# Moving preparation work of a fused scan and expert kernel to later units, and adding constant products to TensorE's waits

## What was changed

It changes only the order and the place of work, plus some products whose results nobody reads.

- No expert weights are loaded ahead of the rows of B and C; from unit 4 on one expert's weights are loaded in each unit, before in every second one.
- For half 1, the softplus (`soft`), the running sums with the restart ratios (`sums`) and the store of the rows of B and C (`store_rows`, split off `steps`) go from before unit 4 to units 6, 7 and 4.
- The guards (`guards` on GpSimd; their ScalarE part is now called `mods`) go from unit 2 to units 9 and 8; the bias rows to units 10, 12 (`brows`) and 14; `XG` from unit 12's to unit 14's chunk.
- The first group's inverse exponentials come in three pieces instead of two, all behind the exponentials of unit 2; those of the second group in units 1 to 3 instead of 0 to 3. `prod 1` goes behind the scan of unit 2.
- The carried state is stored without its restart ratio, which is applied when half 1 is seeded.
- At the end of half 0 VectorE's `norm2` goes ahead of `d` of unit 22, and ScalarE's exponential for the gates (`mid4`) ahead of the tanh of the first two experts (`act1`).
- `warm`: 6 + 6 products with the identity at the end of half 0, and 5 at the end of half 1.

```diff
--- before.py
+++ after.py
@@ -51,7 +51,7 @@
 SRING = 4
 GRING = 4
 WE_B1, WE_B11 = WE - 2 * MH, WE - MH
-EARLY_W = 4
+EARLY_W = 0
 DEDICATED, LOWS = 4, [0, 1, 2, 3, 6]
 GPE = 2
 NBIAS, LOW = NE * MH, 64
@@ -91,7 +91,7 @@
             out += [("ysum", (step - 1, j)) for j in share(SIZES[(step - 1) % NG], k)]
         return out
 
-    def unit(u, beside=(), experts=None, late=()):
+    def unit(u, beside=(), experts=None, late=(), before_d=()):
         step, k = divmod(u, KC)
         x = experts
         out = []
@@ -102,12 +102,12 @@
                 out += [("hid", x)] + [("h11", x + 1)] * (x + 1 < NE)
             out += [("seed", u)]
         if u > 1:
-            out += [("prod", 0)] * (u == 2) + [("prod", u - 1), ("wc", u)]
+            out += [("prod", 0 if u == 2 else u - 1), ("wc", u)]
         out += sums(u)
         if x is not None:
             out += [("second", x)]
         if u >= HALF:
-            out += [("d", u)]
+            out += list(before_d) + [("d", u)]
         ahead = u + (2 if u < HALF - 1 else 1)
         if ahead < NU and u != HALF - 2:
             out += [("exp", ahead)]
@@ -123,8 +123,11 @@
         if k == KC - 1:
             out += [("load_c", step + CRING - 1)] * (CRING <= step + CRING - 1 < STEPS)
         if step + 1 < STEPS:
-            out += [("inv", (step + 1, j)) for j in share(SIZES[(step + 1) % NG], k)]
+            n = SIZES[(step + 1) % NG]
+            out += [("inv", (step + 1, j)) for j in (share(n, k) if step else range(n * max(k - 1, 0) // (KC - 1), n * k // (KC - 1)))]
         out += [("scan", u)]
+        if u == 2:
+            out += [("prod", 1)]
         if k == KC - 1 and u < HALF:
             out += [("save", u)]
         return out + list(late)
@@ -143,18 +146,19 @@
         e, wait = divmod(x - NE, 2)
         return out + [("lo", DEDICATED + LOWS[-1] + e)] * (wait == 0 and e < NE - DEDICATED - LOWS[-1])
 
-    items = [("exp", 0), ("ub", 0), ("steps", 1), ("exp", 1), ("ratios", 0), ("inv0", 0)]
+    items = [("exp", 0), ("ub", 0), ("steps", 1), ("exp", 1), ("ratios", 0)]
     w = EARLY_W
     for u in range(HALF):
-        beside = {0: [("inv0", 1)], 1: [("soft", 1)], 3: [("sums", 1), ("load_bias", 0)], 2: [("guards", 0)],
-                  8: [("bias", 0)], 11: [("bias_low", 0)], 16: [("res", 0)]}.get(u, [])
-        if u >= 4 and u % 2 == 0 and w < NE:
+        beside = {0: [("inv0", 0), ("inv0", 1)], 1: [("inv0", 2)], 4: [("store_rows", 1), ("load_bias", 0)], 6: [("soft", 1)],
+                  7: [("sums", 1)], 8: [("mods", 0)], 9: [("guards", 0)], 10: [("bias", 0)], 12: [("brows", 0)],
+                  14: [("bias_low", 0)], 16: [("res", 0)]}.get(u, [])
+        if u >= 4 and w < NE:
             beside = beside + [("load_w", w)]
             w += 1
         items += unit(u, beside)
     first = [([], [("gate_y", 0), ("mid0", 0)]),
-             ([("mid1", 0)], [("mid2", 0)]),
-             ([("norm2", 0), ("mid3", 0)] + h1(0) + h1(1), [("mid4", 0)]),
+             ([("warm", 6), ("mid1", 0)], [("mid2", 0), ("warm", 6)]),
+             ([("mid3", 0), ("h1", 0), ("h1", 1)], [("mid4", 0), ("act1", 0), ("act1", 1)]),
              ([("mid5", 0)], [("h11", 0)] + q(0) + q(1) + h1(2) + h1(3) + [("gate_rows", 0)])]
     x, split = 0, 0
     for u in range(HALF, NU):
@@ -162,7 +166,7 @@
         weights = [("load_w", w)] if w < NE else []
         w += len(weights)
         if v < len(first):
-            items += unit(u, weights + first[v][0], None, first[v][1])
+            items += unit(u, weights + first[v][0], None, first[v][1], [("norm2", 0)] * (v == 2))
         else:
             beside = list(weights)
             if v >= 8 and v % 3 == 0 and split < DEDICATED:
@@ -170,13 +174,15 @@
                 split += 1
             items += unit(u, beside, x)
             x += 1
-    items += [("prod", NU - 1), ("res", 1), ("ysum_last", NU - 1), ("gate_y", 1)]
+    items += [("res", 1), ("prod", NU - 1), ("ysum_last", NU - 1), ("gate_y", 1)]
     rest = [[("hid", y)] + [("h11", y + 1)] * (y + 1 < NE) + [("second", y)] for y in range(x, NE)]
     mids = [[("mid0", 1)], [("mid1", 1)], [("mid2", 1)], [("norm2", 1), ("mid3", 1)]]
     for j, m in enumerate(mids):
         items += m
         if rest:
             items += rest.pop(0)
+            if not rest:
+                items += [("warm", 5)]
         if j < 3:
             items += [("hi", e) for e in range(DEDICATED + 5 * j, min(DEDICATED + 5 * j + 5, NE))]
         items += [("lo", e) for e in range(DEDICATED + LOWS[j], DEDICATED + LOWS[j + 1])]
@@ -280,6 +286,7 @@
         H2_PS = [F[1], EB[1][:, 0:512]]
         LG_PS = [F[2], EB[0][:, 512:1024]]
         GT_PS = [F[2], EB[1][:, 0:512]]
+        WARM_PS = F[2][:, 0:TB]
         YACC = [YSA[:, TB:2 * TB], EB[1][:, 512:512 + TB]]
 
         def eb(u):
@@ -332,7 +339,7 @@
 
         def inverses_before(step):
 
-            return SIZES[0] + sum(SIZES[j % NG] for j in range(step))
+            return 2 * SIZES[0] + sum(SIZES[j % NG] for j in range(step))
 
         def segs(t, n):
             return t[:, 0:n * SEG].rearrange("p (n e) -> p n e", e=SEG)
@@ -392,7 +399,7 @@
                 elif what == "load_c":
                     sp.wait_ge(s("ysum_done"), i - CRING + 1)
                     rows(i, N, Ct[i % CRING]).then_inc(c_loaded[i % CRING], 16)
-                elif what == "steps":
+                elif what == "store_rows":
                     store_rows(i)
                 elif what == "load_w":
                     load_w(i)
@@ -447,13 +454,13 @@
                     u = U[:, b * TB + k * CHUNK:b * TB + (k + 1) * CHUNK]
                     gp.tensor_tensor(r, r, u.unsqueeze(1).broadcast_to([P, n, CHUNK]), ALU.mult
                                      ).then_inc(s("ub_done"), 1)
-                    if i == 12:
+                    if i == 14:
                         own.wait()
                         gp.tensor_tensor(tiles(XG[:, :]), tiles(X[:, :]), gbias[:, :].unsqueeze(1).broadcast_to([P, TT, D]),
                                          ALU.add).then_inc(s("xg_done"), 1)
                 elif what == "wc":
                     step, k, b, n0, n = where(i)
-                    pool.wait_ge(s("inv_done"), inverses_before(step + 1) if i else SIZES[0])
+                    pool.wait_ge(s("inv_done"), (i + 1) * SIZES[0] if i < 2 else inverses_before(step + 1))
                     pool.wait_ge(c_loaded[step % CRING], 16 * (step // CRING + 1))
                     r = chunk(Ct[step % CRING], n, k)
                     gp.tensor_tensor(r, r, chunk(IV[step % IRING], n, k), ALU.mult).then_inc(s("wc_done"), 1)
@@ -656,7 +663,7 @@
                             last = mm(O_PS[i][:, e * TB:(e + 1) * TB], ident[0:E, e:e + 1].broadcast_to([E, P]),
                                       gT[i][:, :], start=True, stop=True)
                         last.then_inc(s("gr_ps"), 1)
-                elif what == "bias":
+                elif what == "brows":
                     pe.wait_ge(s("bcols_ready"), 6)
                     pe.wait_ge(s("modb_ready"), 2)
                     for layer in range(2):
@@ -684,6 +691,9 @@
                     first_layer(h11_bank(i), i, H).then_inc(s("h11_ps"), 1)
                 elif what == "second":
                     second(i)
+                elif what == "warm":
+                    for _ in range(i):
+                        mm(WARM_PS, ident, blk(hbT, 1), start=True, stop=True)
 
 
         @block.scalar
@@ -749,7 +759,7 @@
                                  scale=absA[:, n0 + j:n0 + j + 1])
                     last.then_inc(s("exp_done"), 1)
                 elif what == "inv0":
-                    r = slice(0, CHUNK) if i == 0 else slice(CHUNK, TB)
+                    r = [slice(0, CHUNK), slice(CHUNK, 2 * CHUNK), slice(2 * CHUNK, TB)][i]
                     for j in range(SIZES[0]):
                         A(IV[0][:, j * TB + r.start:j * TB + r.stop], CC[:, r], ACT.Exp, scale=negA[:, j:j + 1]
                           ).then_inc(s("inv_done"), 1)
@@ -765,7 +775,7 @@
                       scale=negA[:, FIRST[g] + j:FIRST[g] + j + 1]).then_inc(s("inv_done"), 1)
                 elif what == "soft":
                     soft(i)
-                elif what == "guards":
+                elif what == "mods":
                     act.wait_ge(s("modr_ps"), 1)
                     A(gab[:, :], MODR_PS[:, 0:2 * D], ACT.Identity).then_inc(s("gab_in"), 1)
                     A(mag[:, :], MODR_PS[:, 0:2 * D], ACT.Abs).then_inc(s("gab_in"), 1)
@@ -943,13 +953,14 @@
                     dve.wait_ge(s("exp_done"), i + 1)
                     to = segs(eb(i), n)[:, :, 0]
                     if k:
-                        if k == 1 and step % NG == 0:
-                            dve.wait_ge(s("r_ready"), b + 1)
+                        if i == 1:
+                            dve.wait_ge(s("r_ready"), 1)
                         own.wait()
```

(9 more changed lines are left out.)

## The computation

```python
def step(state, inp):
    x_t, dt_t, B_t, C_t = inp
    A_bar = jnp.exp(dt_t[:, :, None] * A[None])
    B_bar = dt_t[:, :, None] * B_t[:, None, :]
    state = jnp.clip(state * A_bar + B_bar * x_t[:, :, None], -10.0, 10.0)
    return (state, jnp.einsum('bn,bdn->bd', C_t, state))
...
mod = (_silu(L0_c) @ L0_wmod).reshape(L0_c.shape[0], 6, 1, -1)
sa, ca, ga, sb, cb, gb = (mod[:, j] for j in range(6))
ga = (2 * (ga >= 0) - 1) * jnp.maximum(jnp.abs(ga), 0.25)   # the "guards"
gb = (2 * (gb >= 0) - 1) * jnp.maximum(jnp.abs(gb), 0.25)
h = _layernorm(x) * (1 + ca) + sa
x = x + ga * state_space_layer(h)
h = _layernorm(x) * (1 + cb) + sb
# experts, for each e of 16, and a shared one
logits = h @ Wg; gates = softmax over the top 2
y = y + ((silu(h @ W1[e] + b1[e]) * (h @ W11[e] + b11[e])) @ W2[e] + b2[e]) * gates[:, e, None]
x = x + gb * (y + z)
```

## Where the time went without the edit

| | us |
|---|---|
| time, median of 3 runs | 261.72 (260.75 to 262.25) |
| profiled execution, its own time | 262.5 |
| its span on the slowest core, core 7 | 260.3 |
| spans of the cores | 254.2 to 260.3 |
| mean granted TensorE clock, core 7 | 0.819 of full speed |

### One profiled run, no edit

One profiled execution on the slowest core, in us unless ns is written; L12 is line 12 of the kernel. 1 busy time (PEld: TensorE's weight loads), 2 busy tenths in 40 slices (PEclk: granted clock), 3 DMA queues, 4 the chain that ended last, 5 costly groups with the idle time before them and its releaser, 6 DMA issues.

```text
span 260.3 us, 3645 instructions; the slowest of 8 cores (254.2 to 260.3 us)
## 1 busy us (share of the span) xinstructions
PE 179.4 (69%) x1022; PEld 155.4 (60%) x1022; DVE 195.5 (75%) x371; ACT 155.9 (60%) x438; POOL 141.6 (54%) x145
## 2 busy tenths in 40 slices
PE   0784000708070998074989899999999499999993
PEld 0543000506060897062978687888998389999993
DVE  2467591999999994977779999999995883445442
ACT  2368894887877855426396796769345753333330
POOL 5100649929692933430287769796972103466651
PEclk9999555666657555557899999999999959999998
DMA  6917994892863703990154542410000001232200
GB/s 128 282 72 150 211 291 167 247 263 102 184 183 118 266 0 116 242 367 5 24 168 136 132 152 40 142 44 20 20 4 0 0 0 60 66 58 61 52 19 20
DMA packets 13684, 30.01 MB, mean 115 GB/s; under 512 B 3632, under 2 KB 8416, under 8 KB 13664
## 3 DMA queue, kind: packets, MB, share of 16 engines
q1 hardware_dynamic: 12624, 28.78, 39.1%
q10 hardware_dynamic: 1040, 1.01, 1.5%
HBM read 29.35 MB, written 0.43 MB: 114 GB/s over the span
## 4 chain that ended last, share of the span: by engine, by line
PE 31%; DVE 20%; issue 16%; POOL 15%; DMA 11%; ACT 3%; SPq 1%; ACTq 1%; POOLq 1%; DVEq 0%
PE y_sum L555 10%; DVE e L967 8%; PE f L581 8%; POOL S L500 8%; DMA Ct<-bc_rows 8%; PE f L578 3%; POOL Bt L448 3%; POOL Ct L459 3%; DMA wmod_sb<-in_wmod 2%; PE y_sum L598 2%; DVE HID L1059 2%; ACT e L748 2%; DVE DD L961 1%; DVE f L967 1%; SPq L372 1%
## 5 line engine op out<-in xcount | busy, mean ns | idle before, releaser
L555 PE MATMUL y_sum<-Ct,y_order 128*128 128x256 f32 (+1 forms) x200 | 50.8, 417 | 46.8 <-DVE Ct L979 46.8
L748 ACT ACTIVATE e<-CC,absA 128x128 f32<-128x128 f32 x217 | 65.7, 354 | 22.8 <-DVE Ct L979 19.7
L555 PEld LDWEIGHTS y_sum<-Ct,y_order 128*128 128x128 f32 x200 | 40.9, 255 | 53.0 <-DVE Ct L979 24.4
L967 DVE TENSOR_TENSOR_SCAN e<-DD,e 128x774 f32<-128x774 f32 (+1 forms) x34 | 63.6, 1870 | 0.2
L500 POOL TENSOR_TENSOR S<-S,GR 128x512 f32<-128x512 f32 x32 | 43.1, 1346 | 34.3 <-ACT S L822 27.1
L459 POOL TENSOR_TENSOR Ct<-Ct,IV 128x384 f32<-128x384 f32 (+1 forms) x40 | 42.1, 1054 | 31.5 <-ACT IV L764 29.1
L448 POOL TENSOR_TENSOR Bt<-Bt,U 128x384 f32<-128x384 f32 (+1 forms) x39 | 41.1, 1055 | 17.7 <-DMA Bt<-bc_rows 17.7
L581 PE MATMUL f<-h2T,WE 128*128 128x256 f32 x144 | 39.8, 401 | 0.0
L822 ACT ACTIVATE S<-f,WE 128x256 f32<-128x256 f32 x36 | 15.1, 471 | 24.0 <-PE f L575 23.9
L581 PEld LDWEIGHTS f<-h2T,WE 128*128 128x128 f32 x144 | 26.3, 204 | 2.4
L764 ACT ACTIVATE IV<-CC,negA 128x256 f32<-128x256 f32 x58 | 26.6, 497 | 0.5 <-ACT gT L800 0.5
(11 more groups left out here) (187 smaller groups left out, 302.1 us busy)
## 6 DMA issues: line engine op xcount, KB each, us to landing
WE<-in_wexp SPq DMA_DIRECT2D x18, 386.0 KB, 8.4
Bt<-bc_rows SPq DMA_DIRECT2D x6, 768.0 KB, 6.1
Ct<-bc_rows SPq DMA_DIRECT2D x6, 768.0 KB, 6.2
Bt<-bc_rows SPq DMA_DIRECT2D x4, 896.0 KB, 13.1
Ct<-bc_rows SPq DMA_DIRECT2D x4, 896.0 KB, 15.6
GR<-gate_rows SPq DMA_DIRECT2D x26, 128.0 KB, 3.0
GR<-gate_rows ACTq DMA_DIRECT2D x4, 128.0 KB, 5.1
cs<-in_consts SPq DMA_DIRECT2D x1, 336.0 KB, 5.9
```

Of the source, the lines that this page charges most:

```text
L555: last = mm(YSA[:, cols], y_order[:, :], Ct[step % CRING][:, j * TB + cols.start:j * TB + cols.stop], start=first and j == 0, stop=False, ...
L748: last = A(eb(i)[:, j * SEG + 1:(j + 1) * SEG].rearrange("p (t w) -> p t w", w=2), c, ACT.Exp, scale=absA[:, n0 + j:n0 + j + 1])
L967: own(V.tensor_tensor_scan(e, DD[i % 2][:, 0:n * SEG], e, 0.0, ALU.subtract, ALU.min))
```

## Forecast, written ahead of the run

VectorE was taken to bound both halves, by its scans in half 0, except in three stretches; gains there of 1.5 + 3 + 1.8 = 6.3 us would bring 261.7 to 255.4 us, range 251.0 to 260.0.

## On the chip

The kernel now needs 0.58% less time.

| | before | after |
|---|---|---|
| median, 20 runs each, us | 261.03 | 258.72 |
| ratio of the times | | 0.9942 (95%: 0.9917 to 0.9967) |
| span of the slowest core in the profiled execution, us | 260.3 (core 7) | 256.8 (core 2) |
| mean granted TensorE clock of that core | 0.819 | 0.841 |

The change makes the kernel 0.6% faster, 1.5 us of 261 (0.9 to 2.2 us by the interval). Every ratio here is one of means over the runs in which no die ran slower at a lower granted clock (two runs after, 270.9 and 273.7 us, did). The plain medians lie 2.3 us apart. The forecast was 6.3 us. The direction and the range held; the size did not.

The account below looks back on a forecast made before the run.

Parts of the forecast that it names:

- Start: Before unit 4: VectorE waits of 2.44 and 2.82 us mostly go, some comes back through late inverses and guards; net 1.5 us gained.
- End of half 0: Gates' exponential wait (1.58 us) and slow expert products (1.16 us), with quicker transposes, logits and earlier gate store: 3 us gained.
- The term for the exponential: End of half 0: the gates' exponential stood behind two tanh, which cost VectorE 1.58 us.
- The term for the clock: End of half 0: constant products fit the idle 103.4 to 111.3, later ones at the higher clock; slow expert products cost 1.16 us.
- End of half 1: 24 products ahead of the gates' transposes, kept at clock 1.00, take 2.6 us less; VectorE's gate chain leaves about 1.8 us.
- when the clock comes back: TensorE's clock came back only 4 to 5 us into dense work.
- The strongest other side: Late inverses and guards starve VectorE in half 0 by 4 us more, constant products delay transposes 3.5 us: 263 us; slower 0.06.

## Afterwards

### Why the prediction was wrong about the size

The main cause of the measured gain is the order of one small instruction. At the end of half 0 ScalarE computed the gates' exponential, 0.23 us of work, behind the tanh of two experts (and two inverse exponentials, 0.89 us, that stood behind the tanh), and the tanh waited for products at TensorE's lower clock. VectorE stood idle 1.58 us for it. With the exponential ahead of the tanh, the stretch from the logits to the gates fell from 6.54 to 4.96 us on the mean of 8 cores. That edit alone in the old kernel gave a ratio of 0.9927 (0.9887 to 0.9966), no worse than the whole change's 0.9942 (0.9917 to 0.9967). The rest of the change gave and took about the same on top of it. It is not worth nothing without the new order: with the old order put back in the new kernel the ratio was 0.9962 (0.9927 to 0.9997), as the constant products then make the tanh wait less. Two steps of the forecast failed: that the waits taken out of the start would stay out, and that the constant products would have TensorE at the higher clock when the experts' products start.

- **Start, forecast 1.5 us, measured none.** The step was: waits of 5.3 us go, some of that comes back through late inverse exponentials, 1 us through the guards in their new place, and the sums of half 1, 1.9 us of VectorE, only move. The waits did not go as far as that. From the first scan to that of unit 5 the kernel got 3.9 us shorter, but 1.8 us of this is VectorE's work that moved and took 1.92 us in its new place; VectorE's idle time in the stretch fell by 2.1 us, from 8.9 to 6.7. Guards and bias rows took back 1.45 us, and TensorE's sums at the end of half 0 another 0.86 us, which the forecast didn't have. With half 0's rearrangement alone the kernel took 0.9975 of the old time (0.9938 to 1.0013). A small misreading: GpSimd was back on the chunks of C at 42.43, not first at 43.38 with the one of B.
- **Why the start gave only 3.9 us.** ScalarE is the limit up to unit 5. On core 2 of the new kernel it was busy 23.0 us of the 26 between 20 and 46 us of the span; on the four cores where the second scan follows the first at once, 19.7 of the 20.8 us from the first scan to that of unit 5 (20.8 of 25.0 on such cores of the old kernel). With the third piece of inverses put ahead of unit 3's exponentials, VectorE's wait in unit 3 fell from 3.40 to 1.30 us and that in unit 5 rose from 0.75 to 2.54 us. The order within ScalarE mostly chooses where VectorE waits: on the mean of 8 cores unit 5's scan came 0.5 us sooner. The forecast blamed the order and did not count ScalarE's work.
- **The missed term, TensorE's sums.** Their products start from a low clock, and the stage takes 13.7 us on a core where the clock comes up early and stays, up to 17.3 us where it stays at 0.50. In the two kernels with the old start 9 of 16 cores had 13.67 or 13.68 us, their shortest; in the six with the new start 7 of 48 had theirs, 14.03 to 14.06 us. The means of the stage are 14.4 and 15.0 to 16.1 us. Of the difference 0.37 us is a wait of VectorE that moved here (below). The rest goes with the clock. That the new rhythm of the units causes the lower clock is likely from the counts and was not tried by itself.
- **End of half 0, forecast 3 us, measured 1.5 us.** The term for the exponential (1.58 us) was right. The term for the clock was not. The 12 constant products fit the wait without delaying the transposes, and behind them the clock stood at 1.00 on all eight cores, as forecast. But TensorE then waited for the norm and the logits, and on seven of eight cores the first expert's products ran at 0.50 again (1.87 to 1.91 us for four passes, 1.03 us on the eighth); behind the gates they were slow on all eight. The first hidden product came 4.50 us behind the gates, not sooner than the 4.21 us before. On four cores it was 4.90 to 4.98 us: there ScalarE, held up by the slow tanh, copied the transposed gates 1.95 to 2.02 us behind the gates' product, where it was 1.26 us before, and so gave back part of the 1.58 us. Without these products the stretch from half 0's gated sum to the first hidden product took 0.48 us more. The products and the new order also partly replace each other: that stretch took 22.6 us with neither, 21.6 us with either one alone in the rearranged kernel, and 21.1 us with both.
- **End of half 1, forecast 1.8 us, measured 0.5 us or less.** The step was: 24 products of half 1 stand ahead of the gates' transposes, at 1.00 they take 2.6 us less, and VectorE's own chain to the gates leaves 1.8 us of that. The clock still fell to 0.50 in every core, only later, and for a shorter time than before on six of the eight. The stretch from the logits to the gates takes 3.66 to 3.67 us with or without the five constant products, since it is a row of VectorE's own small instructions, and the gates' transposes came 14.25 us behind half 1's gated sum on the mean, where it was 14.83. From half 1's gated sum to VectorE's last instruction the old kernel took 59.4 us, the one after 58.9 us, and the one with half 0's rearrangement alone, which has none of these products, 59.1 us. Nor did the higher clock pay on the one core that had it there: on core 4 of the new kernel the 24 products ran at 1.00 and the transposes came at 13.51 us, but the clock fell behind them, and the whole stretch took 59.6 us, the longest of the eight. As to when the clock comes back, forecast as 4 to 5 us into dense work: on core 7 of the old kernel it was 4.8 us behind the experts' first product at the end of half 0, and 5.7 us behind the first of the 24 products of half 1.
- **The strongest other side** (starved half 0, held up transposes, 263 us) did not come. The transposes were not held up; the starving was real but smaller than what was won ahead of it.

The Trainium skill, "TensorE: Matmul & The Clock Gate", section "What's actually happening", says that the throttled state is the default and that activity releases it. For the waits in the middle of this kernel the trace agrees: 0.50 in the waits, 1.00 within the constant products, 0.50 again after the next waits. At the start of the span the PEclk row shows 1.0 from the first slice on, but the passes there were slow. In the kernel before, core 7, passes of one form (instructions of tile XS, first in the window 18.2:19.2, then in 19.5:20) took:

```profile
L539 PE MATMUL f<-XS,cs x6: 314/421/422, 18.1 to 19.1; 128*128 128x64 f32 x6
L539 PE MATMUL f<-XS,cs x6: 275/275/311, 19.3 to 19.9; 128*128 128x64 f32 x6
```

Up to 19.3 us they started every 0.21 us, behind that every 0.11 us. So here too TensorE started at the lower clock. The trace's first record of the clock is at 19.4 us on this core; the 1.0 in the row's first three slices stands where there is none.

### What to carry to other kernels

When a wait is taken away, add up the busy time of every engine between the two ends of that stretch, and ask which engine's work fills it: here ScalarE's 23 us in 26, so that moving GpSimd's and VectorE's work out won 2.1 us of idle time where 5.3 us of waits had stood. Look for a short instruction that the critical engine needs and that stands in order behind long ones that wait for others; moving it cost nothing here and by itself gave as much as the whole change. Products that only raise the clock are worth what they leave at the moment the critical products start, so read the granted clock of that window and not that of the wait that they fill.

### What was not expected of the hardware

A wait of VectorE moved between halves without any term of the change asking for it. In the kernel before, core 0, it is in unit 27, and in the kernel after, core 0, in unit 17:

```profile
135.97 0.62 DVE L979 TENSOR_TENSOR Ct<-e,Ct 128x448 f32<-128x448 f32 x1 [0.46 <-DVE e L949]
```

```profile
86.19 0.56 DVE L988 TENSOR_TENSOR Ct<-e,Ct 128x384 f32<-128x384 f32 x1 [0.47 <-DVE f L959]
```

The product starts 0.62 us behind the start of the seed ahead of it, where 0.26 us is usual, so 0.36 us are lost. It is in these units on all eight cores of both kernels, moves with the new start and not with the new order of the gates, and explains +0.37 us ahead of half 0's end and the 0.3 us less in half 1. What the engine waits for is not shown by these traces.

The largest part of the spread between cores of one execution is TensorE's clock in one stage, the sums at the end of half 0. In the kernel with half 0's rearrangement alone, core 7, the clock was 0.50 all through them:

```profile
84.00:86.00 2.00, 1.69 (x8) 1.40 (x8) 1.72 (x2) 1.43 (x5) 2.00 (x3) 0.50 0.94 337
88.00:90.00 2.00, 2.00 (x10) 1.87 (x9) 1.91 (x3) 0.00 (x0) 0.57 (x1) 0.50 0.00 0
92.00:94.00 2.00, 2.00 (x10) 1.82 (x8) 1.74 (x6) 1.53 (x6) 1.05 (x2) 0.50 0.00 0
```

and in the kernel before, core 0, it had come up:

```profile
88.00:90.00 2.00, 1.70 (x15) 1.48 (x14) 2.00 (x2) 0.70 (x2) 1.71 (x2) 1.00 0.25 101
92.00:94.00 2.00, 1.44 (x11) 1.03 (x10) 1.85 (x5) 1.64 (x6) 0.29 (x1) 1.00 0.00 0
```

The stage took 17.33 us on the first and 13.67 us on the second, 0.37 us of the difference being the wait above. Since the time is that of the slowest core, a core that falls on the slow side there sets it, and this is larger than the gain of the whole change.
